# One value block between the two banks of a half of the maxima's scores, in a kernel for relative attention and an FP4 feed-forward layer

## The edit

The function that computed both banks of a half is split into one that computes one bank. The wait for the slot stays ahead of the first bank, and the signal to VectorE stays behind the second. Between the two, TensorE's order has one value block if one is due; the value blocks that are due after the second piece of scores follow there as before. No matmul is added or left out, and the streams of the other engines are as before.

```diff
-                def max_half(u, i):
+                def max_bank(u, i, b):
 
                     r, y, half = u % STACKS, i // 2, i % 2
                     t = TILES * (u // H) + y
-                    if i == 0:
-                        pe.wait_ge(stack_in[r], 16 * STACK_DMAS * (u // STACKS + 1))
                     e = half_use(u, i)
-                    take_slot(e)
-                    for b in range(2):
-                        j0 = 1024 * half + 512 * b
+                    if b == 0:
+                        if i == 0:
+                            pe.wait_ge(stack_in[r], 16 * STACK_DMAS * (u // STACKS + 1))
+                        take_slot(e)
+                    for j0 in (1024 * half + 512 * b,):
                         o = slot(e)[:, 512 * b:512 * b + 512]
...
-                    ins.then_inc(slot_ready[e % SLOTS], 1)
+                    if b == 1:
+                        ins.then_inc(slot_ready[e % SLOTS], 1)
...
                         if u < UNITS and i < EXTRA:
-                            max_half(u, i)
+                            max_bank(u, i, 0)
+                            if valued < min(values_by(scored), scored):
+                                values(valued)
+                                valued += 1
+                            max_bank(u, i, 1)
                         elif u < UNITS:
                             max_extra(u)
```

## What the kernel has to compute

```python
Q = (x @ Wq).reshape(B, S, H, dk).transpose(0, 2, 1, 3)      # S = 2048, H = 16, dk = 8
K = (x @ Wk).reshape(B, S, H, dk).transpose(0, 2, 1, 3)
V = (x @ Wv).reshape(B, S, H, dv).transpose(0, 2, 1, 3)
r = _sinusoid_rel_pos(S, dk)
term1 = jnp.einsum('bhqd,bhkd->bhqk', Q, K)
term2 = jnp.einsum('bhqd,kd->bhqk', Q, r)
term3 = jnp.einsum('hd,bhkd->bhk', u, K)[:, :, None, :]
term4 = jnp.einsum('hd,kd->hk', v, r)[None, :, None, :]
scores = (term1 + term3 + _rel_shift(term2 + term4)) / jnp.sqrt(dk)
attn = jax.nn.softmax(scores, axis=-1)
out = jnp.einsum('bhqk,bhkd->bqhd', attn, V).reshape(B, S, H * dv)
attention = out @ Wo + bo
...
x = _layernorm(x + attention)
x = _layernorm(x + ffn_fp4(x))      # silu(gate) * up, then down; each linear on FP4 values
```

## Where the time went without the edit

| what | value |
|---|---|
| time, median of 3 runs | 1003.53 us (1002.67 to 1005.93) |
| the profiled execution, its time | 1001.47 us |
| the profiled execution, its span | 999.7 us |
| TensorE matmuls busy | 847.4 us, 85% of the span |
| VectorE busy | 810.9 us, 81% |
| ScalarE busy | 740.2 us, 74% |
| GpSimd busy | 289.5 us, 29% |

### Its profile

One profiled execution on the slowest core, in us unless ns is written; L12 is line 12 of the kernel. 1 busy time (PEld: TensorE's weight loads), 2 busy tenths in 40 slices (PEclk: granted clock), 3 DMA queues, 4 the chain that ended last, 5 costly groups with the idle time before them and its releaser, 6 DMA issues. The chain is left out here.

```text
span 999.7 us, 50105 instructions
## 1 busy us (share of the span) xinstructions
PE 847.4 (85%) x21425; PEld 636.6 (64%) x21425; DVE 810.9 (81%) x1225; ACT 740.2 (74%) x1374; POOL 289.5 (29%) x1002
## 2 busy tenths in 40 slices
PE   4759999999999999999999999999999973453252
PEld 2416777777777777777777777777777753242242
DVE  4358989889898889898888988898988935689784
ACT  4517989889898989898888989898989852332321
POOL 3362233322232322223233323223322241112211
PEclk9758999999999999999999999999999987675775
DMA  9731112221122211122211122222122000000000
GB/s 241 214 94 50 53 51 58 58 60 54 52 54 56 63 56 55 52 56 58 61 54 53 52 56 61 57 57 53 52 55 63 13 6 0 1 0 0 12 10 21
DMA packets 38970, 54.23 MB, mean 54 GB/s; under 512 B 8921, under 2 KB 30361, under 8 KB 38553
## 3 DMA queue, kind: packets, MB, share of 16 engines
q1 hardware_dynamic: 35840, 48.86, 17.6%
q10 hardware_dynamic: 2912, 2.19, 0.9%
HBM read 44.98 MB, written 5.77 MB: 51 GB/s over the span
## 5 line engine op out<-in xcount | busy, mean ns | idle before, releaser
L647 ACT ACTIVATE et<-banks 128x512 f32<-128x512 f32 x1088 | 645.5, 599 | 79.2 <-PE banks L575 30.4
L575 PE MATMUL banks<-qst,kst 98*32 98x512 bf16 (+3 forms) x4864 | 423.0, 347 | 0.3 <-DMA qst<-shT 0.3
L700 DVE CUSTOM_DVE_ANT_0 masked_scores<-banks,strip 128x1024 bf16<-128x1024 f32 x272 | 333.1, 1225 | 58.0 <-PE banks L528 37.2
L601 PE MATMUL banks<-et,vst 128*32 128x128 f32 x8704 | 349.5, 272 | 7.8 <-ACT o_raw L659 5.5
L705 DVE TENSOR_REDUCE mx<-banks 128x1 f32<-128x1024 f32 x240 | 293.9, 1225 | 34.6 <-PE banks L522 15.3
L601 PEld LDWEIGHTS banks<-et,vst 128*32 128x32 f32 x8704 | 260.6, 109 | 66.9 <-ACT et L647 15.2
L522 PE MATMUL banks<-kst,qst 96*32 96x512 bf16 (+13 forms) x2560 | 189.6, 341 | 13.2 <-DMA qst<-parts_q 7.2
L528 PE MATMUL banks<-kst,qst 96*32 96x512 bf16 (+11 forms) x2496 | 193.5, 348 | 2.4 <-DVE mx L711 2.0
L575 PEld LDWEIGHTS banks<-qst,kst 98*32 98x32 bf16 x4864 | 161.1, 96 | 34.2 <-ACT et L647 2.6
L522 PEld LDWEIGHTS banks<-kst,qst 96*32 96x32 bf16 x2560 | 78.1, 97 | 53.5 <-issue 30.7
L528 PEld LDWEIGHTS banks<-kst,qst 96*32 96x32 bf16 x2496 | 79.0, 98 | 35.8 <-DVE mx L705 3.3
(11 more groups left out here) (141 smaller groups left out, 745.5 us busy)
## 6 DMA issues: line engine op xcount, KB each, us to landing
kst<-parts_k SPq DMA_DIRECT2D x128, 96.0 KB
kst<-parts_k SPq DMA_DIRECT2D x128, 64.0 KB
qst<-parts_q SPq DMA_DIRECT2D x128, 48.0 KB
kst<-parts_k SPq DMA_DIRECT2D x128, 32.0 KB
qst<-parts_q SPq DMA_DIRECT2D x128, 32.0 KB
parts_q<-prt SPq DMA_DIRECT2D x21, 128.0 KB, 4.7
turn_sb<-turn SPq DMA_DIRECT2D x8, 256.0 KB, 8.0
qst<-parts_q SPq DMA_DIRECT2D x128, 16.0 KB
```

The costliest lines, as they stand in the source:

```text
L575: ins = pe.matmul(o[32 * g:32 * g + 32, cols], kst[0:STACK_ROWS, r, v, j], qst[0:STACK_ROWS, r, v, cols], start=(cols.start == 0), stop=(c ...
L601: ins = pe.matmul(pv_bank[32 * x:32 * x + 32, out_cols], vst[:, u % 3, jb, :], et[:, g, 128 * x:128 * x + 128], start=(p == 0), stop=(p == T),
L647: act.activation(et[:, n % ETS, :], piece(m), ACT.Exp, scale=SCALE).then_inc(piece_taken, 1)
L700: dve.tensor_tensor_reduce(out=masked_scores[:, e % SLOTS, :], in0=slot(e), in1=strip[:, at:at + 1024], scale=1.0, scalar=-3.0e38, op0=ALU ...
```

## A guess before measuring

The prediction took TensorE's stream of blocks to set the pace. It added 63 unit boundaries x 0.22 us = 13.9 us, put at 13 us, to 1003.5 us: 1016.5 us, between 1008 and 1021 us.

## Timing with the edit

New time over old: 1.0176, so slower.

The kernel after the change takes 1021.28 us (median; 1020.67 to 1022.02) beside 1003.10 us before it in the same comparison: a ratio of 1.0176, 95% interval 1.0155 to 1.0197, or 18.2 us more. It is slower, as forecast; the time lies 0.28 us above the upper end of the range, 1008 to 1021 us.

A forecast was written before the change was run, and what follows sets the result against it.

The forecast's parts named there:

- What sets the pace: In the long middle, TensorE's stream of blocks sets the pace, busy 542.93 of 550 us; VectorE follows at that pace.
- The stall at the unit's end: Before the next unit's first maxima, TensorE's loss grows from 0.17 to 0.39 us, as VectorE needs as long as before.
- That no work was added: In TensorE's stream nothing is added or removed; one value block of 0.215 us moves ahead of the second bank.
- That the loss is one block more on the way from a unit's first bank to its last: From a unit's first bank to its last: one block more, 0.22 us, then the same reduction, then the next unit.
- The term 63 unit ends x 0.22 us = 13.9, put at 13 us: At 63 unit boundaries 0.22 us each is lost, 13.9 us; 13 us after a little less for the first units.
- "Nothing is added" and "only a shift" inside a unit: Inside a unit the hand-over to VectorE, 0.22 us later in each place, is only a shift; no loss was counted.
- the uneven spacing of pieces as covered by three banks: At ScalarE, unequal gaps between pieces of scores are buffered by three banks of scores; no loss was counted.
- The strongest way to the other side: At unit boundaries the value block fills TensorE's wait, taking back 0.17 us each: 993 us; chance of faster 0.06.

## Review

### Why the prediction was right, and where its sizes were off

The prediction said slower, 1016.5 us from 1003.5; measured were 1021.28 us, just above its range. The main cause is shown: the slot of the unit's last full place is handed to VectorE one value block later, and the next unit's first maxima, which need that slot, wait for VectorE. With the block moved in this one place of eight the kernel took 1014.06 us, 11.2 us more than before and thus 11.2 of the 18.2 us. With the block moved just as early but ahead of both banks of a slot, so that it no longer adds a block between a unit's first bank and its last, it took only 1006.47 us. The forecast of 13 us had the right cause in its only term; the other 7 us were in no term, and only the width of the range nearly took them in.

- **What sets the pace.** It was said that TensorE's stream does, and that inside a unit the later hand-over is only a shift. This nearly held (the last bullet but one has what it left out): VectorE follows TensorE at 1.31 to 1.32 us a place before and after, apart from a place with an extra transpose (1.37 us in both).
- **The stall at the unit's end.** TensorE's wait for VectorE, between a piece of scores and the next unit's first maxima, was said to grow from 0.17 to 0.39 us. The piece of scores and the maxima behind it went from 0.39 to 0.61 us apart; less one block of 0.22 us, that is 0.17 and 0.39. VectorE's part, 1.38 us from its start to the maxima, did not change.
- **That no work was added.** This held: the instruction count is 50105 in both. The Trainium skill, "PSUM — Partial Sum Buffer", section "Engine vs sequencer instructions", says that matmuls start and complete in program order. The trace agrees: with the block between the banks VectorE starts 0.88 us after the unit's first maxima matmul, and 0.66 us with the block elsewhere.
- **That the loss is one block more on the way from a unit's first bank to its last.** There are 44 blocks before the change and 45 after it. With the value block moved just as early, but ahead of the first bank, there are 44 again, and the kernel took 1006.47 us. So neither the early value block nor the uneven spacing of the pieces costs much; its place between the two banks does. Removing VectorE's half of the last reduction (leaving out those maxima) took the stall away and 16.7 us with it, though that includes the 0.17 us a unit which the kernel before lost too.
- **The term 63 unit ends x 0.22 us = 13.9, put at 13 us; nothing was said to absorb it.** This was slightly over-sized: in the 15 units that open a group of four, TensorE has another wait, for ScalarE's copy of the results, right behind, and a later arrival shortens that one. There the block moved in the last full place alone costs 0.05 us, not 0.22, and in the 48 others 0.23. Measured: 11.2 us.
- **"Nothing is added" and "only a shift" inside a unit: the term that was missing.** With the block moved in all places but the last the kernel still took 1010.90 us, 8.1 us over the kernel before. One thing of this belongs to that kernel alone: VectorE, which needs 1.14 us for the reduction before, cannot start on the last slot as early as it did, and that costs 0.04 us in a unit. Two things were left out of the sum. Each place with the block between the banks is longer by 0.006 us (7.96 against 7.92 us over six places), some 0.04 us in a unit, 63 x 0.04 = 2.5 us. Why it is longer stays open; with the block ahead of both banks it is longer by only 0.002 us, though that order changes between value and score blocks as often. And the shift rows, a small transfer that a unit's first piece of scores needs, leave 0.19 us later relative to that piece (3.20 us ahead of it, not 3.39), because ScalarE begins an exponential just ahead of the copy that feeds the transfer; the prediction took the uneven spacing of pieces as covered by three banks and did not follow this other work of ScalarE. The kernel after waits for them 1.0 us in 550 us where the kernel before waits 0.7; by all six profiles it is about 1.6 us in the kernel, so this part is between 0.4 and 1.6 us. That the later copy is its cause is read from the traces and was not tested alone.
- **The strongest way to the other side**, that the block would fill the wait at the unit's end and give 993 us, did not happen: between the banks it stands behind that wait, not in it. With the block ahead of the banks it does stand in it, and at 1006.47 us the kernel is still no faster than before, since the last piece then comes sooner by the same block.

The parts, 11.2 us for the last full place, 2.5 us for the longer places and 0.4 to 1.6 us for the shift rows, make 14 to 15 of 18.2 us. The other 3 to 4 us are irregular: single longer units, in some of which TensorE stands for 0.3 to 0.8 us waiting for nothing that the trace shows, twice even in the middle of a block (at 276.32 and 668.01 us of the kernel after). Their cause is open.

```profile
276.32 0.10 PEld L528 LDWEIGHTS banks<-kst,qst 96*32 96x32 bf16 x2 [0.70 <-issue]
...
668.01 0.14 PEld L602 LDWEIGHTS banks<-et,vst 128*32 128x32 f32 x3 [0.81 <-issue]
```

The Trainium skill, "Perfetto Trace Analysis", section "Optimization Strategy", says that a gap that keeps repeating on the engine that should be saturated can mean that buffers have run out. The trace agrees: the gap of 0.17 us, later 0.39 us, comes in the ordinary units at the first maxima, and its releaser is the reduction that frees one of only two slots. A third slot was not tried, as all eight banks are in use.

### What to carry to other kernels

In this kernel the order of one block was worth 11.2 us at one point of the cycle. A producer that signals behind the last part of a buffer should write the parts back to back: other work put between them lengthens the hold of the buffer even when the producer stays as busy as it was. To price such a reordering, look for the one point in the cycle where producer and consumer lose their regular step (here a short place at the unit's end) and count the blocks on the loop through that point; in the regular part the same delay costs nearly nothing. Then follow every small message that shares the moved order, such as a copy and its transfer: here such a transfer, late now and then already, had 0.19 us less lead and was late in 3 to 5 of some 47 units instead of 1 or 2.

### What the runs showed that was not expected

VectorE's reductions have more slack than their durations suggest, but less than one block of TensorE: a `tensor_reduce` shown with 1.23 us was followed by the next reduction 1.14 us after its start (510.07 to 511.21), while the slots came 1.31 us apart. So it could follow 0.17 us faster than it had to, and a slot that would have been ready 0.22 us sooner was taken up only 0.17 us sooner. And a stall taken away at one point (by a shorter last reduction) moved, in one unit of four, wholly into another wait (ScalarE's copy of the results, 2.2 to 8.8 us), so that a cut of 0.39 us in the stall was worth 0.33 us in the ordinary units and nothing in the others.
